# Queries and keys of self-attention in plain float32, scores in row groups, no block-diagonal tile

### Which function is being tuned?

```python
q = heads(x @ Wq.T)          # 16 heads of 32, x is layer-normalised
k = heads(x @ Wk.T)
q_r = q @ Wdown; k_r = k @ Wdown; v_r = v @ Wdown     # per head
attn = softmax(q_r @ k_r.T * scale)
y = (attn @ v_r) @ Wup
out = y @ Wo.T
```

### Which lines change?

The queries and the keys are projected with one plain float32 matmul per tile, straight from the raw weight and an unsplit copy of the transposed x (`x32`), so `wq` and `wk` have no split. The queries come first. The keys are copied to `ks` as they stand, and the folded queries to `qs`; the block-diagonal tiles and their zeroing on GpSimd are gone (their place holds the hidden rows). A score unit is now one head of each 128-row tile, with plain matmuls of 32 rows that lie in different row groups for different units; `wo` is therefore loaded in strips, as `xo` was. The eight small loads of the fold's diagonal go to ScalarE's queue. A raw buffer that held `wq` or `wk` is loaded again when the projection has ended. The order on the engines:

```diff
 # TensorE
-            pe.wait_ge(s["xt_lo_done"], 2)
-            project("wk", (0, 1), bank[0], "k_ready", staged=True)
-            project("wk", (2, 3), bank[1], "k_ready")
-
+            pe.wait_ge(s["x32_done"], 2)
+            project_plain("wq", (0, 1), bank[2], "q_ready")
+            project_plain("wq", (2, 3), bank[3], "q_ready")
...
-            project("wq", (0, 1), bank[2], "q_ready", staged=True)
-            project("wq", (2, 3), bank[3], "q_ready")
-            split_ready("wv")
+            project_plain("wk", (0, 1), bank[0], "k_ready")
+            project_plain("wk", (2, 3), bank[1], "k_ready")
             pe.wait_ge(s["folds_done"], 2)
-            for j in range(NB):
-                rows("wv", j, xt, bank[4 + j][0:T, :]).then_inc(s["v_ready"], 1)
             for half in range(2):
                 pe.wait_ge(s["qraw_done"], half + 1)
                 pe.matmul(bank[6 + half][:, 0:2 * PT], fold_q[:], ...
+            split_ready("wv")
+            pe.wait_ge(s["xt_lo_done"], 2)
+            rows("wv", 0, xt, bank[4][0:T, :]).then_inc(s["v_ready"], 1)
+            pe.wait_ge(s["ks_done"], 2)
+            pe.wait_ge(s["qs_done"], 2)
+            scores(range(HQ))
+            rows("wv", 1, xt, bank[5][0:T, :]).then_inc(s["v_ready"], 1)
             split_ready("ctx0")
             split_ready("xk")
             pe.wait_ge(s["v_done"], 1)
             context_keys(0, 0)
-            for u in range(4):
-                scores(u)
...
-                if u + 4 < UNITS:
-                    scores(u + 4)
+                if u in (1, 3):
+                    scores((u + 3, u + 4))
 # ScalarE
-            split_hi("wv")
-            act.wait_ge(s["kbd_zeroed"], 2)
-            ... diagonal_hi, raw queries ...
+            raw_queries(0)
+            raw_queries(1)
+            split_hi("wv", (0,))
+            own_keys(0)
+            split_hi("wv", (1,))
+            own_keys(1)
             split_hi("ctx0")
-            split_hi("xk")
             for j in range(NB):
                 act.wait_ge(s["v_ready"], j + 1)
                 act.activation(v[:, j], bank[4 + j][0:T, :], ACT.Copy).then_inc(s["v_done"], 1)
+            split_hi("xk")
 # GpSimd
-            for part in bd:
-                pool.memset(f32(part[:]), 0.0).then_inc(s["kbd_zeroed"], 1)
```

More of the change, by code:

```diff
@@ L66 @@
 CROSS_SPLITS = {0: ("f1", (0,)), 1: ("f1", (1,)), 2: ("f2", (0,)), 4: ("f2", (1,))}
-SLOT = {"wk": 0, "wq": 1, "wv": 2, "ctx0": 0, "xk": 4, "ctx1": 1, "xv": 5, "wo": 3, "xq": 4, "xo": 0,
+SLOT = {"wv": 2, "ctx0": 0, "xk": 4, "ctx1": 1, "xv": 5, "wo": 3, "xq": 4, "xo": 0,
         "f0": 3, "f1": 1, "f2": 5, "f3": 4, "f4": 2, "f5": 0, "g0": 3, "g1": 1, "f6": 5, "f7": 4, "g2": 2, "g3": 0}
+PLAIN = ["wq", "wk"]
 SPLITS = list(SLOT)
-STAGED = [n for n in SPLITS if n not in ("wv", "ctx0")]
+STAGED = PLAIN + [n for n in SPLITS if n not in ("wv", "ctx0")]
 def on_pool(name, half):
@@ L103, in both @@
     return [part[index] for part in pair]
-SEMS = ("zeroed kbd_zeroed consts_done w2_step rows_ready rsilu_done rhf_done turned ident_in diag_in had_in small_in wide_in bo_in "
-        "stats_done aggr_done veps_done rstd_done xn_done xt_ready xt_hi_done xt_lo_done "
+SEMS = ("zeroed padded consts_done w2_step rows_ready rsilu_done rhf_done turned ident_in diag_in had_in small_in wide_in bo_in "
+        "stats_done aggr_done veps_done rstd_done xn_done xt_ready x32_done xt_hi_done xt_lo_done "
         "folds_ready folds_done had_done split_hi split_lo pool_lo "
-        "k_ready kbd_hi_done kbd_lo_done q_ready qraw_done qf_ready q_hi_done q_lo_done v_ready v_done "
+        "k_ready ks_done q_ready qraw_done qf_ready qs_done v_ready v_done "
         "ck_ready ck_done cv_ready cv_done "
@@ L137, in build @@
         x_in = [sem(f"x_in_{j}") for j in range(NB)]
-        arrived = {(n, h): sem(f"in_{n}_{h}") for n in SPLITS for h in range(2)}
+        arrived = {(n, h): sem(f"in_{n}_{h}") for n in PLAIN + SPLITS for h in range(2)}
         slots = [[sb(f"slot{n}_{part}", [P, KC * D], F32R) for part in ("hi", "lo")] for n in range(6)]
@@ L147, in build @@
         xt = [sb(f"xt_{part}", [P, KC, PT], F32R) for part in ("hi", "lo")]
-        bd = [sb(f"bd_{part}", [P, KC, NB, HQ, T], F32R) for part in ("hi", "lo")]
+        hid_rows = [sb(f"hid_{part}", [P, FT * PT], F32R) for part in ("hi", "lo")]
         hs = [sb(f"hs_{part}", [P, KC * SE], F32R) for part in ("hi", "lo")]
         keys = over("keys", "hs_hi", [P, NB * KC * SE])
-        cross = over("cross", "bd_hi", [P, KC * PT + 2 * NB * QT])
+        cross = over("cross", "hid_hi", [P, KC * PT + 2 * NB * QT])
         k2 = keys[:].rearrange("p (j c s) -> p j c s", j=NB, c=KC)
+        own = over("own", "hid_lo", [P, 3 * KC * PT])
+        x32, ks, qs = (own[:, n * KC * PT:(n + 1) * KC * PT].rearrange("p (c n) -> p c n", c=KC) for n in range(3))
         q2 = cross[:, 0:KC * PT].rearrange("p (c n) -> p c n", c=KC)
@@ L199, in build @@
         hsplit = [part[:, 0:HSLOTS * PT].rearrange("p (b t) -> p b t", b=HSLOTS) for part in hs]
-        hid = [part[:].rearrange("p c j h t -> p (c j h t)").rearrange("p (f t) -> p f t", f=FT) for part in bd]
+        hid = [part[:].rearrange("p (f t) -> p f t", f=FT) for part in hid_rows]
         def weight(name):
@@ L236, in slot_free @@
             for sem_name, value in {
-                    "ctx0": (("k_ready", 2),), "ctx1": (("q_ready", 2),), "xq": (("ck_ready", 8),), "xo": (("cv_ready", 3),),
+                    "xq": (("ck_ready", 8),), "xo": (("cv_ready", 3),),
                     "f0": (("y1_ready", 2),), "f1": (("cv_ready", 6),), "f2": (("cv_ready", 6),), "f3": (("cq_ready", KC),),
@@ L256, in load @@
                 before = STAGED[STAGED.index(name) - 2] if name in STAGED[2:] else None
+                if before in PLAIN:
+                    sp.wait_ge(s["q_ready" if before == "wq" else "k_ready"], 2)
+                    before = None
                 for half in range(2):
@@ L267, in load @@
                         dst = source(name)[:, half * n:(half + 1) * n]
-                    elif name == "xo":
+                    elif name in ("wo", "xo"):
                         src = dram[name].rearrange("(h r) (m n) -> r h m n", h=HQ, m=KC)
@@ L282, in _ @@
             sp.dma_start(ident[:], dram["ident"]).then_inc(s["ident_in"], 16)
+            load("wq")
             load("wk")
[L284 to L290, removed]
             load("wv")
@@ L300, in _ @@
             sp.dma_start(bv[:], dram["bv"].to_broadcast([KP, D])).then_inc(s["wide_in"], 16)
-            for name in STAGED[3:]:
+            for name in STAGED[STAGED.index("xk") + 1:]:
                 load(name)
@@ L372, in _ @@
             pool.memset(ones[:], 1.0).then_inc(s["consts_done"], 1)
+            for n in range(NB):
+                for part in context(n):
+                    pool.memset(f32(part[:, :, S:SE]), 0.0).then_inc(s["padded"], 1)
             pool.wait_ge(s["consts_done"], 3)
@@ L431, in project @@
                 last.then_inc(s[ready], 1)
+            def project_plain(name, mts, out, ready):
+                w = source(name).rearrange("p (c d) -> p c d", c=KC)
+                for o, mt in enumerate(mts):
+                    for c in range(KC):
+                        if mts[0] == 0 and o == 0 and c % 2 == 0:
+                            pe.wait_ge(arrived[name, c // 2], 16)
+                        last = pe.matmul(out[:, o * PT:(o + 1) * PT], w[:, c, mt * P:(mt + 1) * P], x32[:, c], start=c == 0, stop=c == KC - 1)
+                last.then_inc(s[ready], 1)
             def rows(name, j, tokens, out, first=True):
@@ L455, in context_values @@
                     last.then_inc(s["cv_ready"], 1)
[L457 to L463, removed]
+            def scores(us):
+                for u in us:
+                    if u >= 4:
+                        pe.wait_ge(s["pt_done"], u - 3)
+                for mt in range(KC):
+                    for u in us:
+                        j, h = u // HQ, u % HQ
+                        r, tokens = slice(DH * h, DH * (h + 1)), slice(j * T, (j + 1) * T)
+                        last = pe.matmul(bank[h][0:T, mt * T:(mt + 1) * T], qs[r, mt, tokens], ks[r, mt, tokens], start=True, stop=True)
+                        if mt == KC - 1:
+                            last.then_inc(s["sc_ready"], 1)
             def transpose_p(u):
@@ L471, in attend @@
             def attend(u):
-                j, mt = u // KC, u % KC
+                j, h = u // HQ, u % HQ
                 pe.wait_ge(s["pt_done"], u + 1)
-                for h in range(HQ):
+                for mt in range(KC):
                     head = mt * HQ + h
-                    last = pe.matmul(bank[6 + j][DH * h:DH * (h + 1), mt * T:(mt + 1) * T], v[:, j, head * DH:(head + 1) * DH],
-                                     pt[:, u % 2, h * T:(h + 1) * T], start=True, stop=True)
```

(66 more changed lines are left out.)

### What does the profiler show before the change?

One profiled execution on the slowest core, in us unless ns is written; L12 is line 12 of the kernel. 1 busy time (PEld: TensorE's weight loads), 2 busy tenths in 40 slices (PEclk: granted clock), 3 DMA queues, 4 the chain that ended last, 5 costly groups with the idle time before them and its releaser, 6 DMA issues. The chain is left out here.

```text
span 235.2 us, 4100 instructions; the slowest of 8 cores (232.4 to 235.2 us)
## 1 busy us (share of the span) xinstructions
PE 195.2 (83%) x1648; PEld 166.6 (71%) x1648; DVE 152.3 (65%) x233; ACT 109.0 (46%) x246; POOL 76.5 (33%) x60
## 2 busy tenths in 40 slices
PE   0159999999999999799893599699949919859993
PEld 0149978988776787699573289699949918647772
DVE  3896895636324689165949648734496899799502
ACT  2255865899853414467241434245547312650300
POOL 3910000222410057012013217268944499044000
PEclk9999999999999999959979689999988985979999
DMA  5997946064512222522200220685325550000002
GB/s 156 247 220 265 208 108 181 3 217 143 151 31 89 89 89 92 178 89 95 92 4 0 92 89 1 115 231 105 98 86 176 178 180 3 0 0 0 3 0 78
DMA packets 8841, 24.58 MB, mean 105 GB/s; under 512 B 1880, under 2 KB 2136, under 8 KB 8822
## 3 DMA queue, kind: packets, MB, share of 16 engines
q1 hardware_dynamic: 8822, 24.32, 35.3%
HBM read 23.85 MB, written 0.46 MB: 103 GB/s over the span
## 5 line engine op out<-in xcount | busy, mean ns | idle before, releaser
L905 DVE TENSOR_TENSOR slot_lo<-raw,slot_hi 128x1024 fp32r<-128x1024 f32 (+1 forms) x28 | 38.7, 1393 | 5.9 <-ACT slot_hi L717 5.9
L717 ACT ACTIVATE slot_hi<-raw 128x1024 fp32r<-128x1024 f32 (+1 forms) x36 | 36.7, 1048 | 9.6 <-DMA raw<-in_wk 5.6
L97 PE MATMUL bank<-xt_hi,slot_hi 128*128 128x224 f32 x112 | 34.0, 303 | 1.8 <-DVE xt_lo L924 1.3
L98 PE MATMUL bank<-xt_lo,slot_hi 128*128 128x224 f32 x112 | 33.5, 299 | 0.0
L99 PE MATMUL bank<-xt_hi,slot_lo 128*128 128x224 f32 x112 | 33.2, 297 | 0.0
L97 PE MATMUL bank<-slot_hi,xt_hi 128*112 128x256 f32 (+1 forms) x88 | 29.0, 329 | 1.0 <-DVE xt_lo L985 1.0
L98 PE MATMUL bank<-slot_lo,xt_hi 128*112 128x256 f32 (+1 forms) x88 | 28.5, 323 | 0.0
L99 PE MATMUL bank<-slot_hi,xt_lo 128*112 128x256 f32 (+1 forms) x88 | 28.3, 321 | 0.0
L350 POOL TENSOR_TENSOR slot_lo<-raw,slot_hi 128x1024 fp32r<-128x1024 f32 (+1 forms) x9 | 19.3, 2147 | 25.7 <-ACT slot_hi L717 25.7
L97 PEld LDWEIGHTS bank<-xt_hi,slot_hi 128*128 128x128 f32 x112 | 24.4, 218 | 2.8 <-DVE xt_lo L924 1.6
L98 PEld LDWEIGHTS bank<-xt_lo,slot_hi 128*128 128x128 f32 x112 | 24.3, 217 | 0.0
(11 more groups left out here) (129 smaller groups left out, 444.1 us busy)
## 6 DMA issues: line engine op xcount, KB each, us to landing
raw<-in_f SPq DMA_DIRECT2D x16, 512.0 KB, 4.0
raw<-in_g SPq DMA_DIRECT2D x8, 512.0 KB, 5.4
raw<-in_wk SPq DMA_DIRECT2D x2, 512.0 KB, 7.4
raw<-in_wq SPq DMA_DIRECT2D x2, 512.0 KB, 10.6
work<-in_wv SPq DMA_DIRECT2D x2, 512.0 KB, 8.5
raw<-in_xk SPq DMA_DIRECT2D x2, 512.0 KB, 9.7
raw<-in_xv SPq DMA_DIRECT2D x2, 512.0 KB, 4.3
raw<-in_wo SPq DMA_DIRECT2D x2, 512.0 KB, 4.3
```

The source lines that it names most:

```text
L97: pe.matmul(out, w[0], m[0], start=start, stop=False)
L98: pe.matmul(out, w[0], m[1], start=False, stop=False)
L717: act.activation(hi, src, ACT.Copy).then_inc(s["split_hi"], 1)
L905: dve.tensor_tensor(lo, src, f32(hi), ALU.subtract).then_inc(s["split_lo"], 1)
```

### How long did it take before?

| | us |
|---|---|
| median of 3 runs (236.07 to 238.57) | 238.46 |
| the profiled execution | 237.51 |
| its span on the slowest core | 235.2 |
| busy TensorE | 195.2 |
| busy VectorE | 152.3 |
| busy ScalarE | 109.0 |
| busy GpSimd | 76.5 |

### Faster or slower?

Change in run time: +3.9%.

| | before | after |
|---|---|---|
| median, us | 237.50 (236.07 to 238.57, 4 runs) | 246.69 (245.53 to 247.69, 4 runs) |
| ratio to before, 95% interval | | 1.0389 (1.0306 to 1.0472) |
| span of the slowest core, us | 235.2 | 245.0 |
| busy TensorE, us | 195.2 | 198.6 |
| busy VectorE, us | 152.3 | 136.6 |

The kernel is 3.9% slower. VectorE and ScalarE are busy 15.7 and 9.5 us less (5.75 us of VectorE's are the second normalise, which no longer drags), and TensorE is busy hardly longer. The ratios leave out executions in a slower state that every kernel here falls into at times, while medians are of all runs, so the ratio is the number to go by.

The account below looks back on a forecast made before the run. TensorE was taken to bound the kernel up to about 94 us, behind the start; the earlier start was spent by 41.2 us, later units gave back 0.8 us and sooner weights some more: 237.0 us, 8 in 10 between 233.0 and 241.5.

Parts of the forecast that it names:

- The second normalise is freed when GpSimd's two memsets go: At the start, on VectorE: 6.30 us before; both rows normalised by about 7.3 us, x transposed and copied by 9.4.
- the first half of the first weight: Weight load at the start: there at 7.6 us; the second half, estimated at 11 to 12 us, bounds the gain.
- Queries and keys end near 26.4 us: TensorE's projections: 0.38 us a plain 224-column matmul against 0.33 us for three passes; end near 26.4 us instead of 29.4.
- The split of `xk`: ScalarE splits xk only after the last value row is copied; with hand-overs, TensorE waits 4 us.
- the sum: Start gains against dearer later steps: second context key block starts at 41.2 us, as before.
- Scores in row groups: Score matmuls on TensorE: from 4.9 us for 24 passes to 2.6 to 2.9 us, at most 0.08 us a matmul.
- The later four units give back 0.8 us: Later four score units, after the second context key block starts: they give back 0.8 us.
- The rival that it named: The 4 us pause drops the clock to 1.2 GHz for some 6 us of work: ends slower, 241.5 us; slower by over 1%: 0.26.

### Why was the prediction wrong?

The forecast was 237.0 us, a small gain; the kernel took 246.69 us and was 3.9% slower.

**Main cause.** The later score units (4 to 7) are issued two at a time, after the attend steps (probabilities times values) of units 1 and 3, so the scores of units 4 and 6 come later than before. VectorE's program was left as it was: the maximum of unit 4 and a weight split stand ahead of the reciprocal that unit 2's scaling on GpSimd and its transpose need. VectorE waits for TensorE's scores, GpSimd for VectorE, and TensorE for GpSimd: 3.14 us at the transpose of unit 2's probabilities and again at unit 4's, and after each the clock of TensorE is at the lower of its two levels (1.2 of 2.4 GHz), so that passes of 376 columns start 0.31 us apart and not 0.17. From unit 1 to unit 5 the kernel falls back by 10.3 us, 6.3 us of it in the two waits themselves; some 22 passes at 0.14 us more each make another 3 us, by estimate from these rows. With the units issued in pairs in the kernel before and nothing else changed, the time was 246.40 us, ratio 1.039 (1.027 to 1.051); with the units issued singly in the changed kernel it was 239.19 us, ratio 1.008; with the pairs kept and only VectorE's maxima moved behind the reciprocal, the ratio was 1.003 (0.9975 to 1.0091).

The Trainium skill, "TensorE: Matmul & The Clock Gate", Part 1, says that ScalarE and VectorE take their queues strictly first in, first out. The trace agrees: in the changed kernel the reciprocal ran at 55.54 us, behind a maximum that could not start before 53.67 us, and with the maximum moved it ran at 51.57 us.

The Trainium skill, "TensorE: Matmul & The Clock Gate", under its heading on HAM oscillation, tells of a kernel whose waits between groups of matmuls put the clock down again each time. The trace shows this for the waits of 3.14 us, with 0.51 and 0.61 in the windows behind them. It was not each time in the kernel before with its units in pairs: of sixteen waits of 2.5 us on its eight cores, seven left the clock at 1.00. Waits of 0.95 us, with VectorE's maxima moved, left it at 1.00 on every core.

**The steps, one by one.**

- *The second normalise is freed when GpSimd's two memsets go.* Right: 0.55 us in place of 6.30 us, the projections at 9.97 us and not 15.30 us. They waited last for the first half of the first weight, which the prediction had at 7.6 us, as before the change. The Trainium skill, "GPSIMD Engine Reference", section 1, has GpSimd's interfaces to SBUF shared with VectorE; the two traces fit that, but no run here took the memsets away alone.
- *Queries and keys end near 26.4 us, with 0.38 us a plain matmul at the full clock.* Right, even cautious: the query fold began at 25.13 us.
- *The split of `xk`, the weight of the cross-attention's keys, costs 4 us of waiting.* Right in size, 4.23 us, and the half clock behind it came too, which had been given as the way to end slower. Even so the second context key block started at 41.67 us, against 41.2 us in the sum. That is partly luck: the projections ended 1.3 us sooner than forecast, and the lower clock cost some 1.7 us there (12 passes at 0.14 us more, an estimate). With that split moved ahead alone the kernel still took 244.89 us, ratio 1.033: it was not what decided.
- *Scores in row groups take 2.6 to 2.9 us in all.* Right: 0.99 us for the first four units and 0.97 us for each pair, 2.9 us together.
- *"The later four units give back 0.8 us".* Here the prediction failed. The matmuls did shrink, from four times 0.70 us to twice 0.97 us. But the prediction took them for the price of the units and did not ask when the pairs are issued, and who stands in line for their result. The diff moved the scores of units 4 and 6 on TensorE by a whole unit and left the maximum where it was on VectorE; in that stretch the term was not -0.8 but about +10 us.

The rival that it named, a pause in front of the first context keys that drops the clock, was the right kind of loss at the wrong place: the pauses that decided were two that the sum did not have.

What is left of the change is no gain that could be measured either. Without the two waits the kernel stands at 1.003 to 1.008 of the time before, and the lead of the start is spent by 41.67 us, on the wait for `xk` and the lower clock behind it. With single units and that wait gone as well, the ratio was 0.997 (0.9926 to 1.0007). The cores of that run span 228.2 to 234.6 us, against 232.4 to 235.2 us before: most gained, the slowest hardly. On the slowest one, part of the lead went into a late load of the second context, issued at 24.86 us, when the key projection had left its raw buffer, and 15.1 us on its way; on a core where it took 9.1 us the first transpose came 3.2 us sooner. The pairs with VectorE's order fitted and the split of `xk` moved ahead, both at once, were not run.

### What carries over to other kernels?

When a diff moves the issue of a result on one engine, look up the consumer's place in each other engine's program: an engine that takes its work in order makes everything behind that consumer late as well. A wait is followed back until an engine is reached that was not itself waiting; here the wait for GpSimd led over VectorE to TensorE's own order. And a sum of durations is good for a stretch only if each of its waits has been asked for anew.

### What did the runs show of the hardware?

Plain float32 matmuls of 32 rows and 112 columns took as long for one score unit (4 matmuls in one row group, 0.97 us) as for two units (8 in two groups, 0.97 us) or four (16 in four groups, 0.99 us): the groups overlap, and a single one is dearer than the three passes of 448 columns it replaces (0.70 us).

The clock after a wait of TensorE, over the eight cores of one execution each: behind all sixteen waits of 3.14 us in the changed kernel it was at its lower level; behind sixteen waits of 2.5 us, with the pairs in the kernel before, nine times; behind sixteen waits of 0.95 us, with VectorE's maxima moved, never.
